# A finished strip of the adjacency stored in five parts instead of one transfer

**Trace summary.** The page is one execution under the profiler, slowest core; times in us unless marked ns, Lnnn a source line. Parts: engine busy times, 40 slices in busy tenths (PEclk is TensorE's granted clock), DMA queues, the critical chain, the costliest instruction groups (busy, mean ns, idle before and its releaser), DMA issues.

```text
span 1302.8 us, 17794 instructions
## 1 busy us (share of the span) xinstructions
PE 1122.8 (86%) x5370; PEld 828.1 (64%) x5371; DVE 446.5 (34%) x1080; ACT 331.3 (25%) x619; POOL 305.3 (23%) x227
## 2 busy tenths in 40 slices
PE   2566666649999999999999999999999916999996
PEld 0223322337565565656587888888888815999995
DVE  7999988611010101010103122122212252333331
ACT  1677767601111111111110000000010102344432
POOL 1999940000000000000004020202022031444443
PEclk8788778869999999999999999999999957999999
DMA  7243344366242333512367243534442193344442
GB/s 217 101 189 151 164 201 201 158 236 221 95 147 81 121 110 100 203 67 89 130 274 260 97 154 120 171 97 154 137 128 95 47 327 78 60 76 67 69 69 31
DMA packets 76082, 178.94 MB, mean 137 GB/s; under 512 B 12450, under 2 KB 51307, under 8 KB 74373
## 3 DMA queue, kind: packets, MB, share of 16 engines
q1 hardware_dynamic: 63446, 159.72, 35.0%
q0 software_dynamic: 12144, 18.61, 7.0%
q10 hardware_dynamic: 447, 0.00, 0.0%
HBM read 114.37 MB, written 64.61 MB: 137 GB/s over the span
## 4 chain that ended last, share of the span: by engine, by line
PE 73%; DMA 8%; DVE 8%; issue 5%; ACT 3%; SPq 2%; DVEq 0%; POOL 0%; POOLq 0%; ACTq 0%
PE psum L713 34%; PE psum L732 7%; PE psum L695 6%; PE psum L742 6%; PE psum L850 6%; PE psum L861 5%; DMA out_dram<-yb,dest_i 4%; PE psum L779 3%; PE psum L724 3%; DVE pick_m L980 3%; DMA ring<-a_d 2%; DVE pick_s L980 2%; PE psum L716 1%; ACT strip L570 1%; SPq L397 1%
## 5 line engine op out<-in xcount | busy, mean ns | idle before, releaser
L713 PE MATMUL psum<-ring,gp 128*128 128x512 f32 (+1 forms) x1400 | 325.6, 384 | 3.9 <-ACT aT L579 2.0
L713 PEld LDWEIGHTS psum<-ring,gp 128*128 128x128 f32 x1400 | 247.8, 189 | 51.4 <-issue 2.8
L695 PE MATMUL psum<-pick_m,pick_s 128*128 128x400 f16 x616 | 147.9, 396 | 91.9 <-DVE pick_m L980 31.9
L713 PE MATMUL psum<-ring,xp 128*128 128x512 f32 (+1 forms) x700 | 174.5, 397 | 18.6 <-DVE diag_lo L1011 18.6
L695 PEld LDWEIGHTS psum<-pick_m,pick_s 128*128 128x128 f16 x616 | 67.7, 110 | 171.5 <-issue 150.4
L713 PEld LDWEIGHTS psum<-ring,xp 128*128 128x128 f32 x700 | 125.8, 190 | 52.8 <-issue 29.9
L980 DVE TENSOR_TENSOR pick_m<-key,col_h 128x2800 f16<-128x2800 f16 x88 | 151.9, 1727 | 0.0
L499 POOL DMA_INDIRECT rows_d<-rows,slot_i x50 | 49.4, 989 | 306.4 <-DVE slot_i L1107 292.9
L507 POOL DMA_INDIRECT out_dram<-yb,dest_i x54 | 86.2, 1596 | 141.6 <-DMA out_dram<-yb,dest_i 94.7
L478 POOL DMA_DIRECT2D g_d<-g_st x11 | 6.1, 559 | 468.1 <-DVE g_st L1020 468.0
L850 PEld LDWEIGHTS psum<-xbT,w_now 128*128 128x128 f32 x864 | 106.4, 194 | 4.9 <-ACT xbT L632 2.2
(11 more groups left out here) (176 smaller groups left out, 924.0 us busy)
## 6 DMA issues: line engine op xcount, KB each, us to landing
ring<-a_d SPq DMA_DIRECT2D x60, 1280.0 KB, 5.7
a_d<-strip SPq DMA_DIRECT2D x12, 3200.0 KB, 9.0
we<-in_L_ffn_W_dram SPq DMA_DIRECT2D x2, 4096.0 KB, 23.2
xb<-rows_d SPq DMA_DIRECT2D x54, 128.5 KB, 2.1
g_d<-g_st POOLq DMA_DIRECT2D x11, 512.0 KB, 3.0
ring<-a_d SPq DMA_DIRECT2D x10, 320.0 KB, 3.3
xp_f<-in_x_dram SPq DMA_DIRECT2D x1, 3072.0 KB
xs<-in_x_dram SPq DMA_DIRECT2D x1, 3072.0 KB
```

The lines of the kernel that those rows point to most:

```text
L695: pe.matmul(psum[:, ds(off, MC)], pick_s[h][:, k, :], pick_m[h][:, k, :], start=False, stop=False, skip_group_check=True).then_inc(items_d ...
L713: mm = pe.matmul(to[:, 0:w], of, moving, start=(s == 0 and k == 0), stop=last and not mine)
```

**Starting point.**

| what | value |
|---|---|
| time, median of 3 runs (lowest to highest) | 1303.99 us (1303.37 to 1304.19) |
| the profiled execution's own time | 1304.62 us |
| its span in the trace | 1302.8 us |
| mean granted TensorE clock | 0.933 of full speed |
| TensorE matmul busy | 1122.8 us (86%) |
| VectorE busy | 446.5 us (34%) |
| ScalarE busy | 331.3 us (25%) |
| GpSimd busy | 305.3 us (23%) |
| chain that ended last: TensorE / DMA / VectorE / ScalarE | 73% / 8% / 8% / 3% |

**Computes.**

```python
def _gin_agg(h, src, dst, eps, n):
    return (1.0 + eps) * h + segment_sum(h[src], dst, num_segments=n)

def gnn(x, edge_index, ...):
    h = _gin_agg(x, src, dst, eps1, n)
    h = relu(relu(h @ W1a + b1a) @ W1b + b1b)
    h = _gin_agg(h, src, dst, eps2, n)
    return relu(h @ W2a + b2a) @ W2b + b2b

x = x + gnn(layernorm(x), edge_index, ...)
x = x + ffn(layernorm(x))        # 8 experts, gelu, the two with the highest gate scores
```

**Patch.** Each strip is stored in five parts of five source tiles, all 256 targets wide (128 in the last strip). Part 0 waits for the same pair as the whole strip did; each further part waits for one more pair to be emptied, never for more than the 100 there are. So the five parts of the last strip all wait for pair 100. The waits on a strip's store count five transfers instead of one.

```diff
                     for s in strips_of(b):
-                        sp.wait_ge(strip_put[s], 16)
+                        sp.wait_ge(strip_put[s], 16 * QG)
...
             for s in range(STRIPS):
-                sp.wait_ge(evac, min((s + 1) * (SW // DT), ATILES) // 2)
                 w = SW if s < STRIPS - 1 else SLAST
-                sp.dma_start(a_d[s, :, :, 0:w], strip[:, s % 2, :, 0:w].bitcast(F32)).then_inc(strip_put[s], 16)
+                for q in range(QG):
+                    sp.wait_ge(evac, min((s + 1) * (SW // DT) + 2 * q, ATILES) // 2)
+                    ts = slice(q * SG, q * SG + SG)
+                    sp.dma_start(a_d[s, :, ts, 0:w], strip[:, s % 2, ts, 0:w].bitcast(F32)).then_inc(strip_put[s], 16)
             for s in range(STRIPS - 2, STRIPS):
-                sp.wait_ge(strip_put[s], 16)
+                sp.wait_ge(strip_put[s], 16 * QG)
...
                 if c == 0 and s >= 2:
-                    act.wait_ge(strip_put[s - 2], 16)
+                    act.wait_ge(strip_put[s - 2], 16 * QG)
```

**After the run.** The edit saved 0.57% of the run time.

The kernel became faster: 1295.49 us (median of 7 runs, 1293.50 to 1300.69) against 1303.99 us (7 runs of before, 1302.26 to 1305.20). The ratio is 0.9943, 95% interval 0.9927 to 0.9959. Four of the seven runs after took 1293.5 to 1295.5 us and three 1299.5 to 1300.7 us; what holds up the three is not shown. The profiled execution took 1293.50 us, the fastest of the seven; its span is 1291.6 us, and the mean granted clock rose from 0.933 to 0.958.

What follows compares the result with a forecast made beforehand. Strip making was held bound by one-hot tables, matmuls and ScalarE's emptying, unchanged; behind it the last stores bound. Landing 3.0 us later plus some tenths for issues gave 1304.0 + 3.3 = 1307.3 us, range 1302.5 to 1310.0.

Steps and rivals of the forecast that it cites:

- no store lies on the path while strips are made: Strip-making stage: paced by one-hot tables, matmuls and ScalarE's emptying, none touched by the change, so it keeps its pace.
- The end behind the last pair: After pair 100: strip 11 lands at about 267.9 us, strip 12 at 273.7 instead of 270.7, 3.0 us later.
- The tenths for the issues: Last strip's store: five issues in place of one may add some tenths of a us.
- The other side that was named: Strip making: 3200 KB bursts hold up engines; spreading frees about 1 us in each of 11 strips, giving 1296 us; faster 0.17.
- A gain: Whole kernel: faster by over 0.2%, chance 0.17, against 0.27 for within 0.2% and 0.56 for slower.

**Why the prediction was wrong.**

**The step that failed: the prediction held that no store lies on the path while strips are made, so that this stage keeps its pace and adds nothing to the sum. It came out 11.1 us shorter.** The main cause of the outcome is in it: before the change the stores slowed TensorE's register loads. TensorE loads its item registers twice for each group of seven matmuls. While a strip's 3200 KB ran out as one burst of 9 us, each such load took about 0.91 us instead of 0.33 us. TensorE then idled almost 2 us ahead of a group, its granted clock fell to 0.50, and it worked off the backlog at 1.2 GHz; VectorE, whose tables set the pace, waited 16.5 us for it in the stage. With the store in spaced parts the loads met shorter bursts: about as many were slow (50 against 51), but by 17.0 us together instead of 28.2 us; the stage's clock rose from 0.82 to 0.92, VectorE waited 3.1 us, and the last pair was emptied at 251.6 instead of 262.7 us. It is the spacing that does it: with five parts issued all at once the kernel took 1304.9 us, as before, and with whole strips issued two pairs later 1308.0 us. That the register loads are the link was shown from both sides: with whole strips and one load a group instead of two, the clock stayed at 0.93 under the same bursts and the kernel took 1283.75 us (part of that because each group outside the bursts is shorter too); with no stores and extra register loads the clock fell to 0.73 and the last pair came 29 us later than without those loads. With no stores and no extra loads the last pair came at 246.95 us, so of the 15.8 us that the stores cost the stage the change takes 11.1 us back.

**How the trace misled.** The prediction saw that ScalarE waited for TensorE and never for a store, and took the stores to be off the path. A semaphore wait was looked for; but the store acted through the length of another engine's register loads, which no wait shows. The question left out was why TensorE was late. Its idle times of 1.95 and 1.96 us stand inside the burst and nowhere else in that strip; the profile puts the first down to "issue" and the second to ScalarE, though two loads of 0.91 us each fill that one.

**The end behind the last pair, which was to grow by 3.0 us and some tenths for five issues: right, mechanism and all.** It grew by 2.6 us. Three parts of the strip before were still to land when the last pair was emptied; the last of them landed 4.8 us behind that pair (2.3 us before), and the last strip 5.7 us later, as before. The tenths for the issues did not show: the five went out from 252.2 to 258.8 us, while data still moved.

**The other side that was named: right in kind.** Bursts that hold up the engines, about 1 us a strip freed, would give 1296 us; it came to 1295.49 us. The 1 us came from no row and the way through the register loads was not named, so that the sum comes so near is luck. A gain was priced at 0.17, though no row spoke against it.

**The clock.** The Trainium skill's page "TensorE: Matmul & The Clock Gate", section "HAM oscillation — how this bites in real kernels", tells of a kernel in which TensorE waits between groups of matmuls and each next group begins at the lower clock. This trace agrees in kind: a granted clock of 0.50 from 207.5 to 214.0 us, from the second idle time of a burst on. What differs is what TensorE waited for, register loads here and not the matmuls' data.

**What stays open.** How the 11.1 us divide between the longer loads and the lower clock was not separated. Why a register load is slow beside store traffic no row shows. That spaced parts lengthen the loads by less the traces show in part: beside a whole strip's store every load that began 0.7 to 8.1 us behind its issue was lengthened, most to about 0.92 us; beside a part, where no other part was on its way, only those that began 0.7 to 2.1 us behind its issue, and from 1.4 us on they took 0.85 us or less, the later the less. Spaced parts for strips 0 to 10 with the last two strips whole, which by the traces should keep most of the 11.1 us without the 2.6 us, was not tried. Each of these stage times comes from one trace of a kernel.

**What to carry to other kernels.**

A transfer that nobody waits for can still slow a loop whose engines load registers from tables: compare the duration of the register loads inside and outside the transfer before calling it off the path. Where an engine keeps up only narrowly with the one that sets the pace (here matmuls of 1.36 us a group and two loads against 2.06 us of tables, late in the stage), space the traffic out in parts or load registers less often; the second brought more here (1283.75 against 1295.49 us), though that kernel does without half of its register loads and puts some counts in a wrong tile. Behind the last item, where nothing computes, the spacing costs time (2.6 us here).

**What the runs showed of the hardware that was not expected.**

- A load of four registers took 0.33 us without traffic and mostly 0.90 to 0.94 us beside a store (364 GB/s over its 9 us); ScalarE's copies (0.82 us) and VectorE's larger tables (1.66 us on average from 160 us on) kept their length beside a store.
- With idle times of about 2 us ahead of two groups in a row the granted clock fell to 0.50 in the second and stayed there for about 6.5 us. With 1.0 to 1.5 us in the same place after the change it was low for about 3.3 us, and without stores the stage still had a mean clock of 0.93.
- An issue of a store usually took 0.32 us, and 1.2 to 1.4 us when several parts were issued one behind the other at the end.
